# Maxima written into the turned rows, sums normalised out of PSUM, and expert weights loaded during the attention heads

### Which function is being tuned?

```python
def _L1_attn_ref(X, Wq, bq, Wk, bk, Wv, bv, Wo, bo):
    ...
    Q = (X @ Wq.T + bq).reshape(B, S, H, d_head) * scale
    K = (X @ Wk.T + bk).reshape(B, S, H, d_head) * scale
    V = (X @ Wv.T + bv).reshape(B, S, H, d_head)
    scores = jnp.einsum('bqhd,bkhd->bhqk', Q, K)
    causal = jnp.tril(jnp.ones((S, S), bool))
    scores = jnp.where(causal[None, None], scores, -jnp.inf)
    attn = jax.nn.softmax(scores.astype(jnp.float32), axis=-1).astype(X.dtype)
    out = jnp.einsum('bhqk,bkhd->bqhd', attn, V).reshape(B, S, D)
    return out @ Wo.T + bo

def _L1_ffn_ref(...):
    ...
    top_val, top_idx = jax.lax.top_k(logits, TOP_K)      # 4 of 16 experts
    ...
    out = jnp.einsum('etd,edh->eth', (up + 1.0) * glu, down_proj) + down_proj_bias[:, None, :]
```

### What does the change do?

VectorE's row maxima go straight into the sparse tile, now float32, which TensorE turns by a float32 transpose; the scaling is joined with the addition to the queries. The sums are normalised out of the PSUM bank, with no copy by ScalarE; TensorE waits for that before it writes the bank again. The low probabilities and the turned result lie in tiles that are free by then. The output projection multiplies in float32 instead of in three products of 16-bit parts. The expert layer's weights have room of their own for the whole of attention; the projections' scratch is carved out of the gate-up part of that room, and SyncE starts the loads in the heads block, at most two experts at a time.

```diff
+class Carved(Kit):
+    def __init__(self, kit, room):
+        super().__init__(kit.nc, kit.stack, kit.taken)
+        self.room, self.used = room, 0
+    def sb(self, name, shape, dtype=F32):
...
+        piece = self.room[0:shape[0], self.used:self.used + words]
...
+    def start_experts(self, sp):
+        for e in range(L1_EXPERTS):
+            rows_of = slice(2 * e * P, 2 * e * P + 2 * P)
+            sp.dma_start(self.w_gu[:, 4 * e:4 * e + 4, :, :].rearrange("p (b g) k f -> p b (g k f)", b=2),
+                         self.G["moe1_gate_up"][rows_of, :].rearrange("(b p) c -> p b c", p=P)
+                         ).then_inc(self.s_w[e], 16)
+            sp.dma_start(self.w_d[:, 2 * e:2 * e + 2, :],
+                         self.G["moe1_down"][rows_of, :].rearrange("(b p) c -> p b c", p=P)
+                         ).then_inc(self.s_w[e], 16)
+            if e >= 1:
+                sp.wait_ge(self.s_w[e - 1], 32)
...
 (moe_sparse, SyncE)
-                for e in range(E):
-                    if e >= 8:
-                        sp.wait_ge(s_w[e % 8], 32)
-                    expert(e)
-                    sp.wait_ge(s_w[e % 8], 16 + 32 * (e // 8))
-                    expert_down(e)
...
 (attention_projections, GpSimd)
-            pool.tensor_copy(A["ident16"][:], consts[:, 0, :]).then_inc(s_const, 1)
             pool.tensor_copy(masks[:], consts[:, 0:3, :]).then_inc(s_const, 1)
-            pool.tensor_copy(w_o_hi[:], w_o[:]).then_inc(s_wo, 1)
-            pool.wait_ge(s_wo, 1)
-            pool.tensor_tensor(w_o_lo[:], w_o[:], w_o_hi[:], ALU.subtract).then_inc(s_wo, 1)
...
 (attention_heads)
+            G["next_loads"].start_experts(sp)
...
-                    m = pe.matmul(bank[7][:, P * qt:P * qt + P],
-                                  peak_rows[:, n % 2, qt].rearrange("p j e -> p (j e)"), ident16,
-                                  start=True, stop=True, skip_group_check=True)
+                    m = pe.transpose(bank[7][:, P * qt:P * qt + P],
+                                     peak_rows[:, n % 2, qt].rearrange("p j e -> p (j e)"), ident)
...
-                    pe.wait_ge(s_copied, s)
+                    pe.wait_ge(s_part, 2 * s)
...
-            def copy_outputs(s):
-                act.wait_ge(s_pv, SET * (s + 1))
-                if s >= 2:
-                    act.wait_ge(s_part, 2 * (s - 1))
-                act.activation(sums[:, s % 2].rearrange("p t h d -> p (t h d)"),
-                               bank[6][:, 0:4 * SET * V_COLS], ACT.Copy).then_inc(s_copied, 1)
...
-                    dve.tensor_reduce(peaks[:, n % 2, qt, :],
+                    dve.tensor_reduce(peak_rows[:, n % 2, qt, :, PEAK_ROW:PEAK_ROW + 1].squeeze(2),
                                       banks[:, 2 * (n % 2):2 * (n % 2) + 2, P * qt:P * (2 * qt + 1)],
                                       AX.X, ALU.max, negate=True).then_inc(s_max, 1)
-                dve.wait_ge(s_max, 2 * (n + 1))
-                if n >= 2:
-                    dve.wait_ge(s_turn, n - 1)
-                dve.tensor_scalar(peak_rows[:, n % 2, :, :, PEAK_ROW:PEAK_ROW + 1].squeeze(3), peaks[:, n % 2],
-                                  1.0 / PEAK_SCALE, 0.0, ALU.mult, ALU.add).then_inc(s_peak, 1)
...
-                dve.tensor_tensor(rows, rows, bank[7][:, 0:SEQ].rearrange("p (t n) -> p t n", n=P),
-                                  ALU.add).then_inc(s_aug, 1)
+                dve.scalar_tensor_tensor(rows, bank[7][:, 0:SEQ].rearrange("p (t n) -> p t n", n=P), 1.0 / PEAK_SCALE,
+                                         rows, ALU.mult, ALU.add).then_inc(s_aug, 1)
...
-                dve.wait_ge(s_copied, s + 1)
-                out = sums[:, s % 2]
+                dve.wait_ge(s_pv, SET * (s + 1))
+                out = bank[6][:, 0:4 * SET * V_COLS].rearrange("p (t h d) -> p t h d", t=2, d=V_COLS)
...
-                dve.tensor_tensor(sum_parts[:, s % 2], out[:, :, :, 0:ATT_DIM], out[:, :, :, ATT_DIM:2 * ATT_DIM],
-                                  ALU.add).then_inc(s_part, 1)
+                dve.tensor_reduce(sum_parts[:, s % 2].rearrange("p t h d -> p (t h) d"),
+                                  bank[6][:, 0:4 * SET * V_COLS].rearrange("p (h c) -> p h c", c=V_COLS)
+                                  [:, :, 0:2 * ATT_DIM].rearrange("p h (j d) -> p h d j", j=2),
+                                  AX.X, ALU.add).then_inc(s_part, 1)
...
-                if n >= 6 and n % 2 == 0:
-                    normalize((n - 6) // 2)
-            for s in range(SETS - 3, SETS):
+                if n >= 5 and n % 2 == 1:
+                    normalize((n - 5) // 2)
+            for s in range(SETS - 2, SETS):
                 normalize(s)
...
-                    m = three_products(pe, bank[4 + i % 4][:, 0:DIM], at_hi[:, kt, t], at_lo[:, kt, t],
-                                       w_o_hi[:, kt, :], w_o_lo[:, kt, :], kt == 0, kt == KT - 1)
+                    m = pe.matmul(bank[4 + i % 4][:, 0:DIM], at[:, kt, t], w_o[:, kt, :], start=kt == 0,
+                                  stop=kt == KT - 1)
...
 (turned result: ScalarE copies one half of the features, VectorE the other, in place of hi on ScalarE and then lo on VectorE)
```

More of the change, by code:

```diff
@@ L82, in retire_semaphores @@
         self.taken.clear()
+class Carved(Kit):
[3 more added lines that the diff above has]
+    def sb(self, name, shape, dtype=F32):
+        size = 1
+        for n in shape[1:]:
+            size *= n
+        words = size if dtype == F32 else (size + 1) // 2
+        piece = self.room[0:shape[0], self.used:self.used + words]
+        self.used += words
+        if dtype != F32:
+            piece = piece.bitcast(dtype)[:, 0:size]
+        axes = "abcd"[0:len(shape) - 1]
+        return piece.rearrange(f"p ({' '.join(axes)}) -> p {' '.join(axes)}", **dict(zip(axes, shape[1:])))
 def bc(ap, axis, n):
@@ L865, in start, with experts_room @@
             sp.dma_start(self.down_bias[:], G["moe1_down_bias"]).then_inc(self.s_small, 16)
+    def experts_room(self, kit):
+        self.w_gu = kit.sb("moe1_gate_up", [P, 4 * L1_EXPERTS, KT, P])
+        self.w_d = kit.sb("moe1_down", [P, 2 * L1_EXPERTS, DIM])
+        self.s_w = [kit.sem(f"moe1_expert{e}_loaded") for e in range(L1_EXPERTS)]
+    def start_experts(self, sp):
[9 more added lines that the diff above has]
+                sp.wait_ge(self.s_w[e - 1], 32)
 def moe(nc, G, loads):
@@ L1278, in moe_sparse @@
         kit = Kit(nc, stack, G["semaphores"])
-        w_gu = kit.sb("moe1_gate_up", [P, 4 * E, KT, P])
-        w_d = kit.sb("moe1_down", [P, 2 * E, DIM])
+        w_gu, w_d, s_w = loads.w_gu, loads.w_d, loads.s_w
         xt = kit.sb("moe1_xt", [P, KT, TOKENS])
@@ L1353, in moe_sparse @@
         ln = TurnedNorm(kit, "moe1_norm", G)
-        s_w = [kit.sem(f"moe1_expert{e}_loaded") for e in range(8)]
         s_logits = kit.sem("moe1_logits_done")
@@ L1417, in _ @@
             def _(sp):
[L1418 to L1426, removed]
                 sp.dma_start(by_tile(rows[0:TOKENS, 0:DIM]), xn[:]).then_inc(s_rows_x, 16)
@@ L1803, in gate_up @@
                     if j < EXPERT_TILES:
-                        pe.wait_ge(s_w[j % 8], 32 + 32 * (j // 8))
+                        pe.wait_ge(s_w[j], 32)
                     else:
@@ L1892, in start, with attention @@
         sp.dma_start(self.w_o[:], G["w_o"].rearrange("(k p) n -> p k n", p=P)).then_inc(small, 16)
-def attention(nc, G, loads):
+def attention(nc, G, loads, room):
     with ExitStack() as stack:
@@ L1909, in attention @@
             "v": kit.sb("v_parts_and_ones", [P, TILES, ATT_HEADS, V_COLS], F16),
-            "w_o_hi": kit.sb("w_o_hi", [P, KT, DIM], F16),
-            "w_o_lo": kit.sb("w_o_lo", [P, KT, DIM], F16),
             "masks": kit.sb("attention_masks", [P, 3, P], BF16),
-            "ident16": kit.sb("attention_identity16", [P, P], F16),
         }
-        with ExitStack() as inner:
-            attention_projections(nc, G, kit.part(inner), A, loads)
+        attention_projections(nc, G, Carved(kit, room), A, loads)
         with ExitStack() as inner:
@@ L1922, in attention_projections @@
     x, bank, ident = G["x"], G["bank"], G["ident"]
-    v, w_o_hi, w_o_lo, masks = A["v"], A["w_o_hi"], A["w_o_lo"], A["masks"]
+    v, masks = A["v"], A["masks"]
     select = kit.sb("attention_selections", [P, 4, 4, P], F16)
     raw, biases, stack_bias, bv = loads.raw, loads.biases, loads.stack_bias, loads.bv
-    consts, w_o, s_w, s_small = loads.consts, loads.w_o, loads.s_w, loads.s_small
+    consts, s_w, s_small = loads.consts, loads.s_w, loads.s_small
     w_hi = kit.sb("w_qkv_hi", [P, KT, QKV], F16)
@@ L1940, in attention_projections @@
     s_const = kit.sem("attention_consts16_done")
-    s_wo = kit.sem("w_o_split")
     s_mm = kit.sem("qkv_projected")
@@ L1995, in _ @@
             pool.wait_ge(s_const, 4)
-            pool.tensor_copy(A["ident16"][:], consts[:, 0, :]).then_inc(s_const, 1)
             pool.tensor_copy(masks[:], consts[:, 0:3, :]).then_inc(s_const, 1)
```

(64 more changed lines are left out.)

### What did one profiled run look like?

How to read it: one execution, slowest core, us unless ns; L and a number is a source line. 1 busy time by engine, 2 the same in 40 slices (tenths; PEclk the granted TensorE clock), 3 DMA queues, 4 the chain that set the end, 5 groups by cost and what they waited for, 6 DMA issues and landing times. The chain is left out here.

```text
span 688.2 us, 9671 instructions
## 1 busy us (share of the span) xinstructions
PE 549.0 (80%) x2893; PEld 320.0 (47%) x2893; DVE 425.2 (62%) x966; ACT 279.4 (41%) x614; POOL 328.1 (48%) x299
## 2 busy tenths in 40 slices
PE   2997799896767999992996766665498989999980
PEld 1443244343423444441645656565355556665650
DVE  6794887874532444445687999975854435555541
ACT  3678021111232443331896656641234434444440
POOL 2001995721222322332863757634036768877851
PEclk9999999999778999997998999987569999999996
DMA  7000000000097111130000000005668865554447
GB/s 238 1 1 22 25 0 1 0 1 0 1 223 198 47 46 46 47 110 0 2 0 6 2 1 1 1 2 176 188 227 221 231 156 85 85 84 81 80 55 206
DMA packets 37179, 49.86 MB, mean 72 GB/s; under 512 B 6808, under 2 KB 27432, under 8 KB 37136
## 3 DMA queue, kind: packets, MB, share of 16 engines
q1 hardware_dynamic: 24944, 34.46, 16.6%
q0 software_dynamic: 9024, 12.71, 11.0%
q10 hardware_dynamic: 3168, 2.16, 1.0%
HBM read 38.46 MB, written 10.85 MB: 72 GB/s over the span
## 5 line engine op out<-in xcount | busy, mean ns | idle before, releaser
L1483 POOL DMA_INDIRECT moe_sums_dram<-slot_out,slot_row x47 | 76.6, 1629 | 38.7 <-ACT slot_out L1552 24.9
L1816 PE MATMUL banks<-moe_gate_up,slot_x_turned 128*128 (+1 forms) x188 | 90.3, 602 | 0.0
L1010 POOL TENSOR_TENSOR moe_hidden<-moe_activated,moe_scores_spread 128x512 f32<-128x512 f32 x28 | 35.9, 1282 | 97.6 <-DVE moe_activated L1162 64.4
L1711 DVE TENSOR_SCALAR slot_gate<-banks 128x256 f32<-128x256 f32 x47 | 19.9, 424 | 79.6 <-PE banks L1816 79.6
L2243 POOL TENSOR_TENSOR probs_lo<-probs,probs_hi 128x768 f16<-128x768 f32 x32 | 52.5, 1643 | 30.8 <-ACT probs_hi L2269 30.5
L1475 POOL DMA_INDIRECT slot_x<-moe_rows_dram,slot_row x47 | 46.9, 998 | 38.1 <-DVE slot_row L1682 24.1
L569 PE MATMUL banks<-scaled_x,g_masked 128*128 128x512 f32 x112 | 56.7, 612 | 6.5 <-DVE banks L694 6.3
L1144 DVE TENSOR_TENSOR moe_hidden_lo<-moe_hidden,moe_hidden_hi 128x512 f16<-128x512 f32 x28 | 19.4, 692 | 60.7 <-ACT moe_hidden_hi L1036 60.7
L1534 ACT ACTIVATE slot_sigmoid<-slot_gate 128x256 f32<-128x256 f32 x47 | 19.6, 417 | 89.2 <-DVE slot_gate L1711 89.2
L179 PE MATMUL banks<-moe_xt_hi,moe_gate_up_hi 128*128 128x512 f16 x112 | 45.6, 407 | 9.0 <-DVE moe_activated L1162 9.0
L694 DVE TENSOR_TENSOR banks<-banks,target_factors 128x512 f32<-128x512 f32 x60 | 41.5, 691 | 17.7 <-PE banks L569 17.5
(11 more groups left out here) (318 smaller groups left out, 1382.8 us busy)
## 6 DMA issues: line engine op xcount, KB each, us to landing
moe_gate_up<-moe_gate_up_dram SPq DMA_DIRECT2D x16, 512.0 KB, 4.8
moe_down<-moe_down_dram SPq DMA_DIRECT2D x16, 256.0 KB, 2.9
moe_raw_gate_up<-moe_gate_up_dram SPq DMA_DIRECT2D x14, 256.0 KB, 2.7
moe_scores_spread<-moe_scores_dram SPq DMA_DIRECT2D x4, 512.0 KB, 10.2
moe_raw_down<-moe_down_dram SPq DMA_DIRECT2D x14, 128.0 KB, 2.1
w_in_raw<-w_in_dram SPq DMA_DIRECT2D x2, 672.0 KB, 7.4
moe_sums_dram<-zero_rows SPq DMA_DIRECT2D x1, 1152.0 KB, 5.9
residual<-x_dram SPq DMA_DIRECT2D x4, 256.0 KB, 3.8
```

The source lines that it names most:

```text
L1010: pool.tensor_tensor(hid[:, h, :], act_out[:, h, :], row, ALU.mult).then_inc(s_hid, 1)
L1483: pool.indirect_dma_start(sums_dram[j % 2], bass.IndirectOffsetOnAxis(ap=slot_row[:, j:j + 1], axis=0), y[:, j % 4, :], None, compute_op=A ...
L1816: m = pe.matmul(out.rearrange("p (c f) -> p c f", f=P), xgt[:, j % 3, k, :], w_gu[:, bass.ds(4 * e, 4), k, :], start=False, stop=k == KT - 1)
```

### How fast was the old version?

| | before |
|---|---|
| time, median of 3 | 691.04 us |
| time of the profiled execution | 690.0 us |
| its span | 688.2 us |
| TensorE matmul busy | 549.0 us (80%) |
| VectorE busy | 425.2 us (62%) |
| ScalarE busy | 279.4 us (41%) |
| GpSimd busy | 328.1 us (48%) |
| mean granted TensorE clock | 0.918 |
| heads, by the timeline | about 357 to 456 us |
| output projection and norm | about 456 to 472 us |
| second expert layer | about 472 to 688 us |

### What was predicted before the run?

VectorE, busy 19.62 of 20 us, was taken to bound the heads. About 17 us off there, about 3 from drain and output projection and about 4 from earlier loading gave 691 - 24 = 667 us, range 658 to 677.

### Did it help?

The edit saved 3.3% of the run time.

The changed kernel took 666.85 us (median of four runs, 666.38 to 667.46) beside 690.72 us of the kernel before on the same chip: a ratio of 0.9674, 95% interval 0.9637 to 0.971, so about 3.3% faster. Its profiled execution has a span of 665.3 us, 22.9 us less than before.

A forecast was written before the change was run, and what follows sets the result against it.

The forecast's parts named there:

- a wait and not work: Heads, VectorE: the scaled copy of the maxima, 24.2 us or 0.756 us a unit, looks like waiting and is removed.
- The heads were put at 98 us: Heads: the stage lasts about 98 us for 32 units; at 2.5 us a unit after, 0.55 x 32, about 17 us off.
- The pace of 2.93 us: Heads before the change: VectorE's operations sum to 93.8 us for 32 units, 2.93 us a unit.
- the 2.1 us left for VectorE: Heads after the change: VectorE needs about 2.1 us a unit, though it does not get all of that.
- TensorE's 2.0 us a unit: Heads: TensorE is busy 13.24 of 20 us, 2.0 us a unit; its float32 turns add about 0.2 us.
- Drain and output projection: After the heads: the drain loses ScalarE's copies, the projection its two-step split before the first product, about 3 us saved.
- Loading the weights earlier: Second expert layer: tile 15 waits for weights until 562.07 us, the sixteenth could begin at about 557; about 4 us saved.
- The way to end slower: Heads: ring closed at 3.1 us a unit, 12 MB of weights outlasting the heads, about 697 us; slower given 0.03.
- the ring: Heads: engines close in load wait on each other, so 2.5 us a unit; float32 turns and PSUM reads might close it.

### Why the prediction held, and where its terms were off

The prediction was 667 us with a range of 658 to 677; measured were 666.85 us. The main cause was named rightly: VectorE held up the heads, and its scaled copy of the maxima, 24.2 us for 32 times four columns, was a wait and not work. Put back alone into the changed kernel, that copy made the kernel take 685.45 us in place of 666.85 and the heads 2.56 us for each of their 32 units (2.59 before the change, 1.91 after); 18.6 of the 23.9 us were lost again. The granted clock in the heads stayed at 1.00 with the copy put back, so its rise there from 0.88 is not the reason. Put back with its input in PSUM it took 164 to 167 ns each time, and the kernel 669.03 us. What it waited for is read from the kernel before: all 24 copies that took over 0.5 us ended 31 to 35 ns after a subtraction on GpSimd, and the eight others, with no GpSimd instruction beside them, took 175 to 178 ns. So the main cause of the 3.3% is the end of a wait behind GpSimd, which showed in the profile as VectorE's busy time. The prediction saw a wait, but did not say for what.

That the total was met within 0.2 us is luck, because errors in the terms of the sum cancelled:

- The heads were put at 98 us and 3.06 us a unit before the change, and 2.5 after, which makes 17 us. Both are too high. The 98 us began at the end of the projection block; from the first addition to the queries to the last there are 80.4 us, 2.59 us a unit. The 2.5 us were an allowance for engines that wait on each other in a ring; the heads went at 1.91 us, close to GpSimd's own work (52.5 us of subtractions and 6.0 us of additions in all, 1.83 us a unit). The term measured 21.3 us.
- The pace of 2.93 us that came from adding up VectorE's durations was no lower bound either: units went by every 2.59 us. Neighbouring records overlap a little: in the kernel before an addition to the queries starts at 402.26 us, while the record of the copy before it ends at 402.35. For the same reason the 2.1 us left for VectorE after the change were no bound: its durations there sum to 70.2 us, 2.19 us a unit, and units went by every 1.91. TensorE's 2.0 us a unit took over the 3.06; its 13.24 of 20 us make 1.71 us of a unit of 2.59.
- Drain and output projection were to give 3 us. The drain gave 0.3 us, and the projection with its norm became 0.9 us longer: VectorE's addition of each tile's product now comes each 0.86 us (439.86, 440.72, 441.58) where it came each 0.72 to 0.74 us (462.12, 462.86, 463.58). The float32 products set that pace: TensorE is without a gap for 7.07 us over eight tiles. The split that was left out saved 0.5 us in front (the first of these additions starts 5.0 us after the last normalisation, 5.5 before), and the eight additions took 1.3 us more behind (from the first start to the last 6.55 us in place of 5.24).
- Loading the weights earlier was to give 4 us, since the sixteenth tile was held until 562 us and could have begun at about 557; the same figures, 506.62 us and 15 tiles of 3.24, make 555.2. The sixteenth tile came 6.1 us sooner after the first gate product (49.6 us in place of 55.7), and the stretch from there to the end lost 4.7 us. With the loads put back alone the gate products took 160.6 us in place of 155.8. Reading that wait by when the next work could have begun, and not by its share of the chain (11.2% for the gate-up loads alone), was right.
- Routing in front of the expert layer became 1.8 us longer, which was not foreseen: the 32 router products took 6.98 us in place of 5.00. Before the change they ran partly at the full granted clock, and after it at 0.50 throughout. The early loads are not the reason, since with the loads put back the routing took 37.7 us as well.
- The way to end slower, that float32 turns and reads from PSUM close the ring at 3.1 us a unit, did not come about. The longer turns are there (297 ns on average, 229 before), and TensorE stands at 18.7 of 20 us, but the heads go at 1.91 us a unit even so.

The second half of the change, normalising out of PSUM, is the smaller part, and by its durations the same thing: with ScalarE's copy and the addition out of SBUF put back alone the kernel took 674.91 us, and that addition 918 ns in place of 370; the two were not put back apart. The Trainium skill, page "SBUF — State Buffer", section "Who interferes with whom", states that VectorE and GpSimd share a pair of SBUF ports, that the one which comes second waits until the other's whole instruction is done, and that this concerns VectorE's instructions with two SBUF inputs and those like a tensor_scalar that can go into a two-port mode, and not a reduction. By that rule the trace agrees on VectorE's side: put back into the changed kernel, the copy out of SBUF took 170 to 1453 ns and out of PSUM 164 to 167, the additions to the queries with one input in PSUM never took over 425, and the reductions out of PSUM that add the parts took 365 to 374. Whether the copy ran in a two-port mode is not shown by any row.

What is left is seen by the same reading: the multiplication with the inverse sums, still between two SBUF tiles, took 292 ns at its shortest and 820 on average after the change. GpSimd itself is now busy 19.07 of 20 us, so by these numbers taking that wait away as well would soon meet GpSimd; that was not tried.

What stays open is why the granted clock during the router products is 0.50. All four runs with a part undone share the float32 projection and the long routing (37.6 to 37.7 us), so the projection is a suspect, but no run changed it alone.

### What carries over to other kernels?

Where a small operation has a mean duration far from its shortest, look at minimum, median and maximum and at what GpSimd is doing when it ends: busy time can be a wait. Then ask where the operands lie, before asking how to remove the operation: leaving a small intermediate in PSUM gave back nearly all of it (669.03 us in place of 685.45) with the operation still there. And a load that fills 80 us of the chain of waits is worth only the time by which the next engine could have started earlier, here about 5 us.

### What did the runs show of the hardware that was not expected?

Moving 281 GB/s into SBUF beside the heads cost them nothing (1.91 us a unit with it, 1.90 without). The Trainium skill, page "SBUF — State Buffer", section "Who interferes with whom", states that a DMA never contends with a compute engine; the trace agrees, with those two numbers.

The unchanged multiplication with the inverse sums went from 582 to 820 ns on average: 4 of its 16 waited behind GpSimd before, and 15 after, each ending about 0.15 us after a GpSimd instruction. Neither GpSimd's 19.07 of 20 us nor the copy's wait being gone explains that: with the copy put back GpSimd was busy about 14 of 20 us, 8 of the 16 waited, longer, and the average was 845 ns. What sets it is open. VectorE's busy share in the heads was between 96 and 98% (19.28 to 19.64 of 20 us) in kernels of 1.91, 1.98 and 2.56 us a unit, so it said nothing of how fast the heads went.

TensorE's clock in the routing, by the granted clock in one-microsecond windows: before the change TensorE stood idle from about 465.2 to 470.8 us, and its clock fell from 1.00 to 0.50 shortly before it began again; the clock came back to 1.00 during 473 to 474, fell again at about 477, and so gave the router products (474.8 to 479.8) their first two microseconds at 1.00. After the change TensorE stood idle from about 445.9 to 450.9, and its clock fell to 0.50 at 449 and stayed there through all of them, though it was busy without a gap from 455 to 462:

```profile
core 0: us, PE busy (x) PEld busy (x) DVE busy (x) ACT busy (x) POOL busy (x), PEclk, DMA share, GB/s
446.00:451.00 5.00, 0.15 (x1) 0.18 (x2) 3.82 (x14) 0.00 (x0) 2.34 (x7) 0.80 0.00 0
451.00:455.00 4.00, 3.66 (x17) 3.29 (x17) 2.98 (x13) 1.06 (x2) 3.52 (x18) 0.50 0.85 284
455.00:462.00 7.00, 7.00 (x34) 6.98 (x35) 0.37 (x2) 0.13 (x1) 0.28 (x2) 0.50 0.58 194
```

(Kernel after; us from and to, then for each engine its busy time and instructions, the granted clock, the share that the DMA engines were busy and the GB/s that they moved.) At 0.50, the lower of its two levels, 1.2 of 2.4 GHz, the same 32 products cost 2 us more.
